# A first stage computed without GpSimd, and block attention with fp16 score products over each head's own rows

**Profiler page.** The page is one execution under the profiler, slowest core; times in us unless marked ns, Lnnn a source line. Parts: engine busy times, 40 slices in busy tenths (PEclk is TensorE's granted clock), DMA queues, the critical chain, the costliest instruction groups (busy, mean ns, idle before and its releaser), DMA issues. The chain is left out here.

```text
span 1607.6 us, 19467 instructions
## 1 busy us (share of the span) xinstructions
PE 1208.3 (75%) x7165; PEld 683.5 (43%) x7187; DVE 972.7 (61%) x1317; ACT 671.9 (42%) x1162; POOL 302.8 (19%) x173
## 2 busy tenths in 40 slices
PE   0013337999953999999999999421999999977998
PEld 0013323444422444447777777211444444433443
DVE  7999962565446322237777777474262625267997
ACT  4022323777741422126666665144323232315554
POOL 3866742133121222000000000440000000000000
PEclk9996557999975999999999999755999999998999
DMA  9000022424240511114666675442210101010001
GB/s 359 4 0 0 0 82 101 189 87 189 105 170 11 197 63 64 53 69 171 249 254 256 253 266 191 131 118 92 118 53 0 52 1 51 12 29 7 32 26 40
DMA packets 38270, 166.62 MB, mean 104 GB/s; under 512 B 4160, under 2 KB 4544, under 8 KB 33728
## 3 DMA queue, kind: packets, MB, share of 16 engines
q1 hardware_dynamic: 29776, 136.96, 23.0%
q0 software_dynamic: 8432, 28.84, 5.2%
HBM read 129.08 MB, written 36.70 MB: 103 GB/s over the span
## 5 line engine op out<-in xcount | busy, mean ns | idle before, releaser
L289 PE MATMUL s_ps<-s_G,s_E 128*64 128x64 f32 x768 | 44.1, 301 | 183.6 <-DVE s_E L217 179.3
L573 PE MATMUL at_ps<-xn,at_W 128*128 (+1 forms) x384 | 176.1, 618 | 7.9 <-DVE xn L412 7.9
L989 PE MATMUL mo_ps<-xn,mo_shared_weights 128*128 128x512 f16 x576 | 130.6, 384 | 7.9 <-DVE mo_shared_weights L1182 7.9
L573 PEld LDWEIGHTS at_ps<-xn,at_W 128*128 128x128 f32 x384 | 75.9, 199 | 105.2 <-issue 105.2
L289 PEld LDWEIGHTS s_ps<-s_G,s_E 128*64 128x64 f32 x768 | 40.5, 207 | 187.1 <-issue 181.7
L248 POOL TENSOR_TENSOR s_G<-s_C,s_tab 128x1024 f32 x32 | 95.7, 3021 | 42.0 <-PE s_ps L289 41.6
L989 PE MATMUL mo_ps<-mo_tile_x,mo_tile_weights 128*128 128x256 f16 (+1 forms) x864 | 98.0, 275 | 2.2 <-DVE mo_tile_x L1214 2.2
L989 PEld LDWEIGHTS mo_ps<-mo_tile_x,mo_tile_weights 128*128 128x128 f16 (+1 forms) x864 | 88.7, 107 | 12.3 <-issue 2.3
L989 PE MATMUL mo_ps<-mo_tile_x,mo_shared_weights 128*128 128x256 f16 (+1 forms) x792 | 89.9, 276 | 2.0 <-DVE mo_tile_x L1214 2.0
L1459 PE MATMUL li_pj<-hT,li_W 128*128 x384 | 85.5, 385 | 6.2 <-DVE li_W L1400 6.2
L989 PEld LDWEIGHTS mo_ps<-xn,mo_shared_weights 128*128 128x128 f16 x576 | 56.2, 99 | 73.7 <-DVE mo_shared_weights L1182 8.0
(11 more groups left out here) (311 smaller groups left out, 2538.1 us busy)
## 6 DMA issues: line engine op xcount, KB each, us to landing
mo_raw<-in_mo_we SPq DMA_DIRECT2D x23, 2176.0 KB, 8.5
at_moe_weights<-in_mo_wn SPq DMA_DIRECT2D x12, 1536.0 KB, 8.7
mo_xs<-s_zero SPq DMA_DIRECT2D x1, 11776.0 KB, 39.4
mo_tile_rows<-mo_xs SPq DMA_DIRECT2D x23, 512.0 KB, 9.2
mo_ys<-mo_rows POOLq DMA_DIRECT2D x23, 512.0 KB, 3.2
at_ffn_weights<-in_ff_w SPq DMA_DIRECT2D x8, 1024.0 KB, 4.9
li_ffn_weights<-in_ff_w SPq DMA_DIRECT2D x16, 512.0 KB, 3.6
mo_raw<-in_mo_ws SPq DMA_DIRECT2D x3, 1536.0 KB, 6.5
```

Of the source, the lines that this page charges most:

```text
L289: mm = nc.tensor.matmul(ps[half:half + 64, w, h // 2], Et[:, w, h, :], Gx[:, w, h], start=(n == 0), stop=(n == len(terms) - 1), skip_group ...
L573: mm = nc.tensor.matmul(ps[:, p, m], W[:, kc, m * D + fc * P:m * D + fc * P + P], xn[:, bass.ds(t, 1), kc].squeeze(1), start=(kc == 0), st ...
L989: mm = nc.tensor.matmul(dst, w[a], x[b], start=(first and i == 0), stop=(last and i == 2))
```

**Starting point.**

- time, median of 3 runs: 1607.96 us (1607.75 to 1610.36)
- the profiled execution's own time: 1609.36 us
- its span: 1607.6 us
- busy: TensorE, VectorE, ScalarE, GpSimd: 1208.3, 972.7, 671.9, 302.8 us
- first stage: from 0 to 231 us
- block attention, its four token tiles: from about 1122 to 1440 us
- granted TensorE clock, 0 to 110.6 us / 110.6 to 238 us / 1155 to 1440 us: 1.00 / 0.63 / 1.00

**Task.**

```python
# first block: H, N, L = 256, 64, 512;  C is the input x, (8, 256, 64) complex
dt = jnp.exp(log_dt)
w = -jnp.exp(log_w_real) + 1j * w_imag
dtA = w * dt[:, None]
K = dtA[:, :, None] * jnp.arange(L)
Cm = C * (jnp.exp(dtA) - 1.0) / w
h = 2 * jnp.einsum('chn,hnl->chl', Cm, jnp.exp(K)).real
...
# fourth block: 16 heads of 32, b = 8, n = 256, a causal mask with decay (two chunks of 128,
# which the kernel computes as one block of 256)
q, k, v = jnp.split(_layernorm(h) @ w_qkv.T + b_qkv, 3, axis=-1)
scores = jnp.einsum('bhcd,bhed->bhce', q, k) * dmask      # dmask = lam ** (c - e) where c >= e
attn = jnp.einsum('bhce,bhed->bhcd', scores, v)
h = h + attn @ w_out.T + b_out
```

**Patch.** In the first stage GpSimd keeps one memset. VectorE makes the first phases and both products of the G operand in the loop, ScalarE makes the other two sets of phases with scaled copies, and the wave offsets move from separate phase wraps into the bias and sign of ScalarE's sines (one wrap for each step instead of two; ten sine calls, eight of them on 64 partitions, instead of six). The products of C with the step factor are made once with the two halves of the partitions holding different terms, and four DMAs copy them to both halves; the clearing of the DRAM rows is issued behind these. TensorE adds both G terms for all channels.

In the block attention the queries and keys are scaled by powers of two and kept as pairs of fp16 (high, low). A head's scores are three fp16 products over its own 32 rows, 24 matmuls in a group in place of 3, in a PSUM tile with one bank for each head and two semaphores for two pairs of heads. The masking is two operations of 128 x 768 in place of three of 128 x 512; the spreading of queries is gone; the rounding pieces move to the query and key projections. The sums go to their own room. TensorE's loop over token tiles is written out.

```diff
+    ORDER = (1, 2, 0)
+    LO, HI = slice(0, 64), slice(64, P)
...
+            sp.wait_ge(s_CD, 1)
+            for Cx, half in ((C1, LO), (C2, HI)):
+                for to in (LO, HI):
+                    sp.dma_start(Cx[to], U[half]).then_inc(s_C, 16)
...
+            m = cs[:, 0:8].unsqueeze(1).to_broadcast([P, CH, 8])
+            L(v.tensor_tensor(u[ORDER[0]], fr[:].unsqueeze(2).to_broadcast([P, CH, 8]), m, ALU.mult))
+            def wrap(i):
+                n = ORDER[i]
+                if i:
+                    dve.wait_ge(s_u, i)
+                    dve.wait_ge(s_ph, i)
+                L(v.tensor_scalar(kk, u[n], cs[:, OFF:OFF + 1], MAGIC, ALU.add, ALU.add))
+                v.scalar_tensor_tensor(out=u[n], in0=kk, scalar=MAGIC, in1=u[n], op0=ALU.subtract, op1=ALU.subtract).then_inc(s_ph, 1)
+            wrap(0)
...
+            v.tensor_tensor(Dp[LO], t0[LO], t3[LO], ALU.mult)
+            v.scalar_tensor_tensor(out=Dp[HI], in0=t2[HI], scalar=-1.0, in1=t3[HI], op0=ALU.mult, op1=ALU.mult)
+            v.tensor_tensor(Dq[LO], t2[LO], t3[LO], ALU.mult)
+            L(v.tensor_tensor(Dq[HI], t0[HI], t3[HI], ALU.mult))
+            wrap(1)
+            dve.wait_ge(s_x, 16)
+            L(v.tensor_tensor(U, C[:, 0], Dp[:].unsqueeze(1).to_broadcast([P, B, CH]), ALU.mult))
+            L(v.tensor_tensor(Cw, C[:, 1], Dq[:].unsqueeze(1).to_broadcast([P, B, CH]), ALU.mult))
+            v.tensor_tensor(U, U, Cw, ALU.add).then_inc(s_CD, 1)
+            wrap(2)
+            dve.wait_ge(s_dec, 3)
+            for i, n in enumerate(ORDER):
+                for w in range(2):
+                    dve.wait_ge(s_wave, 2 * i + w + 1)
+                    ins = v.tensor_tensor(tab[:, 2 * n + w], tab[:, 2 * n + w], dec[:, n], ALU.mult)
+                    ins.then_inc(s_tab, 1)
+            dve.wait_ge(s_tab, 6)
+            dve.wait_ge(s_C, 64)
...
-                    dve.wait_ge(s_G, it * 4 + (2 * w + 2))
-                    v.tensor_tensor(G1[:, w, PEH:], G1[:, w, PEH:], G2[:, w, PEH:], ALU.add).then_inc(s_Gs, 1)
+                    for Gx, Cx, Px in ((G1, C1, tab[:, 0]), (G2, C2, tab[:, 1])):
+                        v.tensor_tensor(Gx[:, w], Cx[:, :, hs].rearrange("p c h -> p h c").unsqueeze(3).to_broadcast(full),
+                                        Px[:, hs, :].unsqueeze(2).to_broadcast(full), ALU.mult).then_inc(s_G, 1)
...
-            with pool.Fori(0, NIT // 2) as it:
-                for w in range(2):
-                    hs = bass.ds(it * (2 * GH) + w * GH, GH)
-                    pool.wait_ge(s_mm[w], it)
-                    for Gx, Cx, Px in ((G1, C1, tab[:, 0]), (G2, C2, tab[:, 1])):
-                        g.tensor_tensor(Gx[:, w], Cx[:, :, hs].rearrange("p c h -> p h c").unsqueeze(3).to_broadcast(full),
-                                        Px[:, hs, :].unsqueeze(2).to_broadcast(full), ALU.mult).then_inc(s_G, 1)
...
+            act.wait_ge(s_dve, N_ARE)
+            a.activation(th[:], are[:], ACT.Tanh, scale=0.5).then_inc(s_small, 1)
             act.wait_ge(s_dve, N_FR)
+            a.activation(sh[:], fr[:], ACT.Sin, scale=TWO_PI / 2).then_inc(s_small, 1)
+            a.activation(chf[:], fr[:], ACT.Sin, scale=TWO_PI / 2, bias=cs[:, RAD:RAD + 1]).then_inc(s_small, 1)
+            for n in ORDER[1:]:
                 for j in range(8):
+                    ins = a.activation(u[n][:, :, j], fr[:], ACT.Copy, scale=float(STEP[n] * j))
+                ins.then_inc(s_u, 1)
+            for n in ORDER:
+                for j in range(8):
+                    ins = a.activation(dec[:, n, :, j], are[:], ACT.Exp, scale=float(STEP[n] * j))
                 ins.then_inc(s_dec, 1)
+            def wave(q, to, half, sign):
+                n = q // 2
+                bias = cs[half, RAD + 1:RAD + 2] if half == LO and sign < 0 else cs[half, RAD:RAD + 1] if half == LO else 0.0
+                return a.activation(tab[to, q], u[n][half], ACT.Sin, scale=-sign * TWO_PI, bias=bias)
+            act.wait_ge(s_ph, 1)
+            wave(2, LO, LO, 1)
+            wave(2, HI, LO, 1).then_inc(s_wave, 1)
+            wave(3, LO, HI, -1)
+            wave(3, HI, HI, 1).then_inc(s_wave, 1)
+            act.wait_ge(s_ph, 2)
+            a.activation(tab[:, 4], u[2], ACT.Sin, scale=-TWO_PI, bias=cs[:, RAD + 2:RAD + 3]).then_inc(s_wave, 1)
+            wave(5, LO, HI, 1)
+            wave(5, HI, LO, 1).then_inc(s_wave, 1)
+            act.wait_ge(s_ph, 3)
+            act.wait_ge(s_C, 64)
+            a.activation(tab[:, 0], u[0], ACT.Sin, scale=cs[:, RAD + 3:RAD + 4], bias=cs[:, RAD + 2:RAD + 3]).then_inc(s_wave, 1)
+            wave(1, LO, HI, -1)
+            wave(1, HI, LO, -1).then_inc(s_wave, 1)
...
+                        for n, Gx in enumerate((G1, G2)):
+                            mm = nc.tensor.matmul(ps[half:half + 64, w, h // 2], Et[:, w, h], Gx[:, w, h],
+                                                  start=(n == 0), stop=(n == 1), skip_group_check=True)
...
+            for m in range(2):
+                a.activation(full[:, m, 0:QD], bqk[:, m], ACT.Square, accum_out=wn[:, 3 + m:4 + m]).then_inc(s_wc, 1)
...
+                    if i >= 3:
+                        act.wait_ge(s_ql, t * (2 * QD) + (i - 2))
+                    a.activation(full[:, i % 3], pj[:, p], ACT.Identity, scale=qs[:, m, 2:3], bias=bsc[:, m, fc:fc + 1]).then_inc(s_pe[p], 1)
+                    act.wait_ge(s_pe[p], t * (NU // 2) + (i // 2 + 1))
                     if i == 0:
+                        for j in range(2):
+                            act.wait_ge(s_sc[j], t * NGR)
+                    a.activation(qk[:, m, 0, fc], full[:, i % 3], ACT.Copy).then_inc(s_qh, 1)
                 for g in range(NGR):
                     b, fc = g // QD, g % QD
                     act.wait_ge(s_av, t * NGR + (g + 1))
+                    a.activation(at[:, fc, b * S:b * S + S], av[:, g % 2, 0:S], ACT.Copy, scale=down[:, 0:1]).then_inc(s_at, 1)
...
             for t in range(NTB):
+                for i in range(2 * QD):
+                    m, fc = i % 2, i // 2
+                    dve.wait_ge(s_qh, t * (2 * QD) + i + 1)
+                    v.tensor_tensor(qk[:, m, 1, fc], full[:, i % 3], qk[:, m, 0, fc], ALU.subtract).then_inc(s_ql, 1)
+                    if i % 2:
+                        round_piece(t * PB + i // 2, t // 2)
...
+                        dve.wait_ge(s_sc[j], t * NGR + (g + 1))
+                        if j == 0:
+                            dve.wait_ge(s_av, t * NGR + max(g - 1, 0))
+                        v.tensor_tensor(pt[:, g % 2, 2 * j:2 * j + 2], sc[:, 2 * j:2 * j + 2, 0:SC], mask[:, fc, 2 * j:2 * j + 2], ALU.mult).then_inc(s_ma2[j], 1)
...
-            with pe.Fori(0, NTB) as t:
+            for t in range(NTB):
...
+                    pe.wait_ge(s_ql, t * (2 * QD) + (2 * fc + 2))
+                    for pair in range(2):
+                        pe.wait_ge(s_ma2[pair], t * NGR + g)
+                        for n, (x, y) in enumerate(order):
+                            for keys, width in ((0, S), (P, P)):
+                                for j in (2 * pair, 2 * pair + 1):
+                                    r = slice(HD * j, HD * j + HD)
+                                    mm = nc.tensor.matmul(sc[:, j, keys + keys:keys + keys + width], qk[r, 1, x, fc, b * S + keys:b * S + keys + P],
+                                                          qk[r, 0, y, fc, b * S + S - width:b * S + S], start=(n == 0 and keys == 0), stop=(n == 2), skip_group_check=True)
+                        mm.then_inc(s_sc[pair], 1)
```

More of the change, by code:

```diff
@@ L37 @@
 HS = 2.0 ** 4
+QS = 2.0 ** 14
 TWO_PI = 2.0 * np.pi * (1.0 - 2.0 ** -22)
+N_ARE, N_FR = 21, 25
+OFF, RAD, NCS = 8, 9, 13
 class Steps:
@@ L67, in s4_stage, with sem @@
     NIT = CH // GH
-    PEH = GH // 2
     STEP = (64, 8, 1)
-    N_FR = 25
+    ORDER = (1, 2, 0)
+    LO, HI = slice(0, 64), slice(64, P)
+    used = []
+    def sem(name):
+        used.append(nc.alloc_semaphore(name))
+        return used[-1]
     with ExitStack() as ctx:
@@ L88, in s4_stage @@
         kb = sb("s4_kb", [P, 2, CH], I32)
-        are, fr, th, sh, chf, t0, t1, t2, t3, Dr, Di = (
-            sb(f"s4_{n}", [P, CH]) for n in ("are", "fr", "th", "sh", "chf", "t0", "t1", "t2", "t3", "Dr", "Di"))
+        are, fr, th, sh, chf, t0, t1, t2, t3, Dp, Dq = (
+            sb(f"s4_{n}", [P, CH]) for n in ("are", "fr", "th", "sh", "chf", "t0", "t1", "t2", "t3", "Dp", "Dq"))
         C1 = sb("s4_C1", [P, B, CH])
         C2 = sb("s4_C2", [P, B, CH])
-        Cw = sb("s4_Cw", [P, B, CH])
-        u = sb("s4_u", [P, 2, CH, 8])
-        kk = sb("s4_kk", [P, 2, CH, 8])
+        dec = sb("s4_dec", [P, 3, CH, 8])
         tab = sb("s4_tab", [P, 6, CH, 8])
[L97 to L100, removed]
+        room = sb("s4_room", [P, 4 * 8 * CH])
+        cut = lambda n: room[:, n * 8 * CH:(n + 1) * 8 * CH].rearrange("p (h j) -> p h j", j=8)
+        u, kk = [cut(n) for n in range(3)], cut(3)
```

(99 more changed lines are left out.)

157 lines of the change are left out of this document (46 added, 111 removed).

**Forecast.** Stages run one after another, so both places set the end; VectorE bounds the first stage's loop, ScalarE its new prologue. 1608 - 62 (first stage) - 34 (attention) = 1512 us, between 1490 and 1537.

**After the run.** New time over old: 0.946, so faster.

The changed kernel takes 1522.14 us, median of 4 runs (1520.49 to 1523.69), beside 1608.21 us before: a ratio of 0.946 (95% interval 0.945 to 0.948), 86 us less. Its profiled execution has a span of 1518.7 us, 88.9 less than before.

A forecast was written before the change was run, and what follows sets the result against it.

The forecast's parts named there:

- 62 in the first stage: First stage: 62 us saved, 23 in the loop without GpSimd and 39 from an earlier loop start.
- 34 in the attention: Block attention: net 34 us saved, from 35 and about 6 saved, 3 and 4 lost.
- The loop was to start near 68 us: First stage's prologue: set by ScalarE, ending near 62 us; loop starts near 68 instead of 106.8, 39 us saved.
- a half step was to take 5.9 us: First stage's loop: five VectorE operations of 1.2 us without GpSimd, 5.9 us, 16 times 94 us.
- the last products and copies: End of the first stage: last matmuls and copies after the loop's half steps, about 7 us.
- The claim behind it: First stage: VectorE slows while GpSimd works; a wrap step takes 6.46 us beside it, 2.29 with it idle.
- 35 us plus 6 forecast: Block attention: 32 groups save 35 us, the first groups and tails of four tiles about 6.
- A group was put at 2.6 us: Attention group: 2.6 us instead of 3.7, with 1.5 for the 24 fp16 score products; VectorE just below at 2.0.
- The strongest way to the slower side: Attention: small 32-row products don't pipeline, 275 ns each, 6.6 us a group, about 1670 us; slower given 0.04.
- 4 us of loss forecast: Attention: rounding pieces against the value evictions on VectorE, with one weight buffer, 4 us lost.
- The longer scale chain: Block attention: a longer scale chain, 3 us lost.

**Why the prediction was right, and where it was off.**

The forecast was 1512 us, from 1608 less 62 in the first stage and 34 in the attention; 1522 us came, inside the range. The main cause of the gain is the first stage: with it alone and the old attention the kernel took 1542.3 us, 66 of the 86 us. The attention brought the other 20, where 34 were forecast. That the sum came within 10 us is partly luck: the attention's groups gave some 10 us more than forecast and the rounding pieces cost 20 more, and the stages that nobody touched were 5 us shorter.

**First stage, 62 us forecast, 62.6 in the trace.** The loop was to start near 68 us, at the end of ScalarE's tables and a wait for the copied C terms, and started at 68.7 (tables done at 66.0, of which 5.8 us were that wait); a half step was to take 5.9 us and took 5.8; the last products and copies were to take 7 us and did (161.7 us, the last half step's first product, to 168.6). The claim behind it was that VectorE is slow because GpSimd works beside it. That is shown for the loop: 24 products on GpSimd on a tile that nobody reads, with no wait between the engines, made the loop's VectorE operations 2.8 to 2.9 us long instead of 1.22 and the kernel 40 us slower. With only the loop's G products given back to GpSimd the kernel took 1546.4 us, 24 more, which is all of the loop's gain (124.4 us from its start to the next stage before, 99.9 after). So in the loop GpSimd's help was worth nothing: VectorE does five operations by itself in place of four and is done sooner. For the prologue's 38 us the reading rests on the two traces alone. Before, the 18 wide operations of damping and wrapping kept VectorE busy for 70.9 us (count, busy us, mean ns, idle before):

```profile
L165 DVE TENSOR_TENSOR s_tab<-s_kk,s_tab 128x2048 f32<-128x2048 f32 x6 | 24.1, 4023 | 0.1
L159 DVE SCALAR_TENSOR_TENSOR s_kk<-s_kk,s_u 128x2048 f32<-128x2048 f32 x6 | 23.9, 3985 | 0.2
L158 DVE TENSOR_SCALAR s_kk<-s_u,s_cst 128x2048 f32<-128x2048 f32 x6 | 22.9, 3823 | 4.0 <-POOL s_u L231 3.9
```

At the pace they have with GpSimd idle (1.28 and 2.29 us) they would take 35. The new prologue has 16 wide operations on VectorE (three wraps instead of six, but the phases and the C products in exchange), and they take 33.4 us. So the count hardly changed and the time halved; but no run changed GpSimd's work in the prologue alone, and how much of the 38 us is GpSimd's absence and how much the rearranged work is not shown. On this the Trainium skill, SBUF — State Buffer, section "Who interferes with whom", says that a VectorE instruction with two SBUF inputs contends with a GpSimd instruction that reads SBUF, and that the port pair they share is an exclusive lock. The trace agrees that they contend. If each held the pair for its whole instruction, a pair of operations would take the sum of the two by themselves, 1.22 + 2.34 = 3.56 us (an estimate from the rows); VectorE and GpSimd went about one for one, but at 2.8 us for a pair, less than that.

**Attention, the groups: 35 us plus 6 forecast, 50.8 in the trace.** The mechanism was right, fp16 products over a head's own rows that overlap, and its size too low. A group was put at 2.6 us, 1.5 for the 24 score products (between 2.1 without overlap and 1.1 with it) and 1.1 for the value products; at the full clock it takes 2.0, of which 1.2 and 0.8. They overlap: the 4,608 columns of a group took 0.86 us where nothing made them wait, 5.4 a nanosecond, and 1.26 us, 3.7 a nanosecond, between maskings, while the fp16 products over all 128 rows came at 256 columns in 113 ns, 2.3 a nanosecond. With the products of a head put one after another the kernel took 1559.4 us, 37 more. Part of that is the pace of the products (1.20 us for 24 against 0.86 at the full clock, 2.04 against 1.45 at the low one), part a granted clock that stays near 0.5 through nearly the whole phase. That order did not take the overlap away: its 1.20 us are still 3.8 columns a nanosecond. The strongest way to the slower side, that small products don't pipeline and cost 275 ns each, did not happen in either order. The Trainium skill, TensorE: Matmul & The Clock Gate, Part 3, says that products whose rows lie in different groups of 32 run at the same time, and the trace agrees, with 0.86 us for the 24 products beside some 2.1 at the pace of 113 ns (an estimate from that row).

**Attention, the rounding pieces: 4 us of loss forecast, 24 us came.** This is the term that was mis-sized, 17.3 us of waits and 7.0 us of slower products. The prediction named the place, the value evictions behind the rounding with one weight buffer, but took it for a delay that TensorE would hardly see. It left out two things. First, one buffer puts each load (3.6 us) in line with each rounding (2.1 us), a cycle of 5.95 us where two projections take 5.2, so by the fourth piece VectorE is late, and the first piece of all arrives 8 us late behind the mask: 17.3 us of TensorE's waits. Second, the clock: after each of the four waits in the value projections (8.39, 2.25, 2.41, 2.51 us) the granted clock was 0.51 to 0.64 for 3.5 us, and the second half of the value products took 7.0 us instead of 5.3, 7 us in all. With a second buffer for the pieces added to the change the kernel took 1501.5 us, 20.7 less, and the value projections of the last three tiles had no wait. Leaving the rounding where it was, behind every second group, would hardly have helped: with it put back there the kernel took 1519 us, 3 less, since with 1.8 us of masking a group of 2.0 to 2.4 us has no room for 1.07 more, and the score phases grew by some 4 us each.

**The rest.** The longer scale chain cost 1.9 us (3 forecast). The stages in between, untouched, were 4.7 us shorter in the profiled execution; part of it can be seen in the expert stage, where the granted clock was 1.00 instead of 0.98 over 140 us; the rest stays open. It isn't a gain of the change that could be counted on: with the first stage alone they were 5.8 us shorter, with the heads' products in sequence 1.3 us longer.

**What to carry to other kernels.**

Where two engines share a stage, take the time of an operation from a stretch in which the other one is idle: if it is less than half of what it takes beside the other, as it was here (1.22 against 2.8 us), the work may be done sooner on one engine. When work is moved to a phase with room to spare, add up not only the engine's time there but the load that it waits for, and ask which eviction stands behind it in the same queue; a second buffer was worth more here than the choice of the place. A wait of TensorE can cost more than its length: behind the four waits of 2.25 to 8.39 us in the value projections the granted clock was low for 3.5 us, which added 7 us. It doesn't always: in the kernel with the heads' products in sequence a wait of 1.90 us was followed by value products at their full pace (5.35 us).

**What the runs showed of the hardware that was not expected.**

- VectorE and GpSimd on different tiles, with nothing to wait for: VectorE's 128 x 1024 product of two fp32 inputs takes 2.8 to 2.9 us instead of 1.22, GpSimd's product of the same size 2.72, where its operation of that size with VectorE idle took 2.34.
- A wait of TensorE of only 2.25 us was followed by a granted clock of 0.64 over the next 3.5 us, and one of 8.4 us by 0.51 over 3.6 us; one of 1.90 us, in another variant, was not followed by a low clock.
- The order of products in the queue went with a different granted clock of a whole phase, 0.52 against 0.91, with TensorE shown busy in 24.9 of 25.0 us at the low clock and in 17.0 of 19.0 us at the higher one.
- Small fp16 products over 32 rows overlapped even with those of one head next to one another in the queue: 24 in 1.20 us at the full clock, against 0.86 with two heads alternating.
